# A down product moved into the last norm's wait, useless TensorE products beside it, and the root issued straight behind the variance

## The edit

The down product of batch B - 2 is cut in two: hidden groups 0 and 1 go to slot 9 of the last phase, ahead of the last batch's transpose in the same slot, and group 2 to slot 10, ahead of the gate products in slot 11; its addition goes from slot 14 to slot 11. In the last phase TensorE does 7, 2 and 4 matmuls of 256 columns on a cleared operand at the ends of slots 5, 9 and 11, into a bank that nothing reads. In the norms the power no longer waits for the negated mean, which has a semaphore of its own and is left out where VectorE normalises.

```diff
@@ -57,7 +57,7 @@
            (1, B - 2): {"oT1": (1, 4), "norm_o": (1, 4), "res": None, "res_v": (1, 4), "bn3": (1, 5), "norm3": None,
                         "rstd3": (1, 5), "norm3_v": (1, 7), "xT3": (1, 12), "hi3": (1, 11), "lo3": (1, 11), "gu0": (1, 15),
                         "gu1": (2, 2), "gu2": (2, 4), "th0": (1, 15), "th1": (2, 3), "th2": (2, 4), "hidden0": (2, 0),
-                        "hidden1": (2, 7), "hidden2": (2, 9), "dn": (2, 12), "add_dn": (2, 14)},
+                        "hidden1": (2, 7), "hidden2": (2, 9), "dn01": (2, 9), "dn": (2, 10), "add_dn": (2, 11)},
            (1, B - 1): {"oT1": (1, 4), "norm_o": (1, 4), "res": None, "res_v": (1, 5), "bn3": (1, 6), "norm3": None,
                         "rstd3": (1, 6), "norm3_v": (1, 8), "xT3": (1, 9), "hi3": (1, 9), "lo3": (1, 10), "gu0": (1, 11),
                         "gu1": (1, 11), "gu2": (1, 11), "th0": (1, 12), "th1": (1, 12), "th2": (1, 12), "hidden0": (1, 13),
@@ -71,6 +71,9 @@
            (1, B - 1): {"oT1": 7, "xT3": 3, "gu0": 0, "gu1": 1, "gu2": 3, "dn": 5}}
 
 LAST_T = (3, 4, 0, 1)
+
+
+BUSY = {5: 7, 9: 2, 11: 4}
 
 
 STAGE_A = {3: dict(bn=None, norm=None, xT=-8, q=-6, k=-5, v=-3, rot_q=-4, rot_k=-3, sq_q=-4, sq_k=-2, hi=-1, lo=1),
@@ -243,6 +246,7 @@
         s_var = [sem(f"variance_{n}") for n in range(4)]
         s_stat = [sem(f"half_stats_{n}") for n in range(4)]
         s_rstd = [sem(f"rstd_{n}") for n in range(4)]
+        s_nmn = [sem(f"mean_negated_{n}") for n in range(4)]
         s_xd = sem("normed_0_first")
         s_xn = [sem(f"normed_{n}") for n in range(4)]
         s_rot = sem("rope_sums")
@@ -420,14 +424,18 @@
                 p, chain = b % 2, s_rstd[n]
                 pool.wait_ge(s_var[n], b + 1)
                 pool.tensor_tensor(VE[:, n, p], MV[:, n, p, :, 1], EPSC[:, 0], ALU.add).then_inc(chain, 1)
-                pool.tensor_tensor(NMN[:, n, p], MV[:, n, p, :, 0], EPSC[:, 2], ALU.mult).then_inc(chain, 1)
-                pool.wait_ge(chain, 3 * b + 2)
+                pool.wait_ge(chain, 2 * b + 1)
                 pool.tensor_tensor(RS[:, n, p], VE[:, n, p], EPSC[:, 1], ALU.pow).then_inc(chain, 1)
 
             def norm(n, b):
-                p = b % 2
-                rstd(n, b)
-                pool.wait_ge(s_rstd[n], 3 * b + 3)
+                p, chain = b % 2, s_rstd[n]
+                pool.wait_ge(s_var[n], b + 1)
+                pool.tensor_tensor(VE[:, n, p], MV[:, n, p, :, 1], EPSC[:, 0], ALU.add).then_inc(chain, 1)
+                pool.tensor_tensor(NMN[:, n, p], MV[:, n, p, :, 0], EPSC[:, 2], ALU.mult).then_inc(s_nmn[n], 1)
+                pool.wait_ge(chain, 2 * b + 1)
+                pool.tensor_tensor(RS[:, n, p], VE[:, n, p], EPSC[:, 1], ALU.pow).then_inc(chain, 1)
+                pool.wait_ge(s_nmn[n], b + 1 - (EARLY if n == 0 else 0))
+                pool.wait_ge(chain, 2 * b + 2)
                 for t in range(TPB):
                     ins = pool.tensor_scalar(XN[n][p][:, t], xs[:, b * TPB + t], NMN[:, n, p, t:t + 1],
                                              RS[:, n, p, t:t + 1], ALU.add, ALU.mult)
@@ -693,7 +701,7 @@
 
             def normalise(b):
                 p = b % 2
-                dve.wait_ge(s_rstd[0], 3 * b + 3)
+                dve.wait_ge(s_rstd[0], 2 * b + 2)
                 for t in range(TPB):
                     ins = dve.tensor_scalar(XN[0][p][:, t], xs[:, b * TPB + t], MV[:, 0, p, t, 0:1], RS[:, 0, p, t:t + 1],
                                             ALU.subtract, ALU.mult)
@@ -701,7 +709,7 @@
 
             def normalise3(b):
                 p = b % 2
-                dve.wait_ge(s_rstd[3], 3 * b + 3)
+                dve.wait_ge(s_rstd[3], 2 * b + 2)
                 for t in range(TPB):
                     ins = dve.tensor_scalar(XN[3][p][:, t], xs[:, b * TPB + t], MV[:, 3, p, t, 0:1], RS[:, 3, p, t:t + 1],
                                             ALU.subtract, ALU.mult)
@@ -1055,9 +1063,9 @@
                         ins = pe.matmul(m[:, n * S:(n + 1) * S], w, XHL[c % 2][:, k], start=(k == 0), stop=(k == 1))
                 ins.then_inc(*fills(f"gu{j}", c))
 
-            def ffn1_out(c):
-                m = into("dn", c)
-                for n in range(NG):
+            def ffn1_out(c, ns):
+                m = into("dn", c) if 0 in ns else psum("dn", c)
+                for n in ns:
                     if c < B - 3:
                         pe.wait_ge(s_hgl, NG * c + n + 1)
                         parts, w = [HGL[:, k, n] for k in range(2)], WDH[:, n]
@@ -1068,7 +1076,14 @@
                         for k, part in enumerate(parts):
                             ins = pe.matmul(m[:, t * D:(t + 1) * D], part[:, t * P:(t + 1) * P], w,
                                             start=(t + n + k == 0), stop=(n == NG - 1), skip_group_check=True)
-                ins.then_inc(*fills("dn", c))
+                if NG - 1 in ns:
+                    ins.then_inc(*fills("dn", c))
+
+            def keep_busy(n):
+
+                pe.wait_ge(*emptied("oT1", B - 2))
+                for _ in range(n):
+                    pe.matmul(bank[6][:, 0:S], JUNK[:, 0, 0], JUNK[:, 1, 0:2].rearrange("q n k -> q (n k)"), start=True, stop=True)
 
             for i in range(-1, NPH + 2):
                 if i == 0:
@@ -1122,8 +1137,12 @@
                     for j in range(NG):
                         for b in due(1, f"gu{j}", i, s):
                             ffn1_in(b, j)
+                    for b in due(1, "dn01", i, s):
+                        ffn1_out(b, (0, 1))
                     for b in due(1, "dn", i, s):
-                        ffn1_out(b)
+                        ffn1_out(b, (2,) if b == B - 2 else range(NG))
+                    if i == NPH:
+                        keep_busy(BUSY.get(s, 0))
                     for b in due(1, "xT3", i, s):
                         pe.wait_ge(s_xn[3], b + 1)
                         norm_t("xT3", 3, b)
```

## The computation

```python
def _layernorm(x, axis=-1, eps=1e-05):
    m = jnp.mean(x, axis=axis, keepdims=True)
    v = jnp.var(x, axis=axis, keepdims=True)
    return (x - m) / jnp.sqrt(v + eps)
...
gate = jnp.einsum('bsd,hd->bsh', x, wg)
up = jnp.einsum('bsd,hd->bsh', x, wu)
h = jax.nn.silu(gate) * up
return jnp.einsum('bsh,dh->bsd', h, wd)
...
x = x + _L0_attn_ref(_layernorm(x, axis=-1), ...)
x = x + _L0_ffn_ref(_layernorm(x, axis=-1), ...)
x = x + _L1_attn_ref(_layernorm(x, axis=-1), ...)
x = x + _L1_ffn_ref(_layernorm(x, axis=-1), ...)
```

## The kernel as it stood

| | us |
|---|---|
| median of 3 runs | 316.78 |
| lowest, highest | 315.78, 316.92 |
| profiled execution: its time | 318.33 |
| profiled execution: its span | 316.3 |

### Profiler output for the unedited kernel

The page is one execution under the profiler, slowest core; times in us unless marked ns, Lnnn a source line. Parts: engine busy times, 40 slices in busy tenths (PEclk is TensorE's granted clock), DMA queues, the critical chain, the costliest instruction groups (busy, mean ns, idle before and its releaser), DMA issues.

```text
span 316.3 us, 8376 instructions
## 1 busy us (share of the span) xinstructions
PE 291.1 (92%) x2820; PEld 206.9 (65%) x2820; DVE 252.4 (80%) x1000; ACT 213.7 (68%) x494; POOL 177.3 (56%) x406
## 2 busy tenths in 40 slices
PE   7759699899999899999999999999999999999966
PEld 4535465577767676868776786666676666666545
DVE  7768979896978877777777777779898989896664
ACT  7472547767567858676776867688678767677911
POOL 5451667777584877777786625444545435353210
PEclk9985989999999999999999999999999999999998
DMA  6987124232213112131202121020211211000001
GB/s 188 329 183 174 46 73 118 54 100 68 73 50 118 54 52 86 51 87 39 60 25 63 38 63 27 25 61 28 59 45 47 57 27 42 27 21 1 19 17 33
DMA packets 23689, 21.57 MB, mean 68 GB/s; under 512 B 3712, under 2 KB 20608, under 8 KB 23648
## 3 DMA queue, kind: packets, MB, share of 16 engines
q1 hardware_dynamic: 23648, 21.05, 23.5%
HBM read 13.18 MB, written 7.34 MB: 65 GB/s over the span
## 4 chain that ended last, share of the span: by engine, by line
PE 53%; DVE 23%; POOL 13%; issue 6%; ACT 4%; POOLq 0%; ACTq 0%; DVEq 0%
PE bank L980 11%; DVE NM L759 7%; PE bank L954 5%; PE bank L1010 4%; PE bank L1023 4%; PE bank L930 4%; POOL XN L432 3%; PE bank L931 3%; PE bank L958 3%; PE bank L891 3%; POOL PB L471 3%; PE bank L1055 2%; POOL RS L425 2%; DVE JUNK L756 2%; PE bank L877 2%
## 5 line engine op out<-in xcount | busy, mean ns | idle before, releaser
L592 ACT ACTIVATE PB<-bank 128x384 f32<-128x384 f32 (+1 forms) x256 | 134.5, 545 | 48.3 <-PE bank L956 24.5
L759 DVE TENSOR_REDUCE NM<-bank 128x2 f32<-128x512 f32 x128 | 83.8, 683 | 19.8 <-PE bank L931 19.3
L954 PE MATMUL bank<-QS,KS 128*128 128x256 f16 x256 | 70.1, 275 | 2.3 <-ACT PB L592 1.6
L980 PE MATMUL bank<-PB,VP 128*32 128x256 f32 (+1 forms) x1024 | 61.7, 358 | 0.5 <-POOL PB L471 0.3
L756 DVE CUSTOM_DVE_ANT_0 JUNK<-bank,MSF 128x256 bf16<-128x256 f32 x128 | 53.6, 419 | 0.0
L754 DVE CUSTOM_DVE_ANT_0 JUNK<-bank,MSF 128x128 bf16<-128x128 f32 x128 | 36.3, 283 | 16.7 <-PE bank L928 16.2
L980 PEld LDWEIGHTS bank<-PB,VP 128*32 128x32 f32 x1024 | 26.7, 109 | 23.5 <-issue 9.0
L471 POOL TENSOR_SCALAR_AFFINE_SELECT PB<-PB 128x512 f32<-128x512 f32 x64 | 41.9, 654 | 0.0
L928 PE MATMUL bank<-KS,QS 96*128 96x256 f16 x128 | 36.4, 287 | 0.0
L930 PE MATMUL bank<-KS,QS 96*128 96x256 f16 x128 | 35.3, 275 | 0.4
L931 PE MATMUL bank<-KS,QS 96*128 96x256 f16 x128 | 34.6, 271 | 0.0
(11 more groups left out here) (99 smaller groups left out, 591.0 us busy)
## 6 DMA issues: line engine op xcount, KB each, us to landing
scr<-PR SPq DMA_DIRECT2D x16, 256.0 KB, 2.7
QS<-scr SPq DMA_DIRECT2D x16, 128.0 KB, 2.6
QS<-scr SPq DMA_DIRECT2D x32, 64.0 KB, 2.8
KS<-scr SPq DMA_DIRECT2D x32, 64.0 KB, 2.8
KS<-scr SPq DMA_DIRECT2D x16, 128.0 KB, 2.9
scr<-PR SPq DMA_DIRECT2D x16, 128.0 KB, 1.9
out_x<-xs SPq DMA_DIRECT2D x8, 128.0 KB, 2.0
W<-in_w SPq DMA_DIRECT2D x1, 576.0 KB, 6.4
```

The lines of the kernel that those rows point to most:

```text
L592: act.activation(PB[:, s % RING, 0:n], scored(i, s)[:, 0:n], ACT.Exp).then_inc(s_e, 1)
L759: dve.tensor_reduce(m[:, s, 0:2], o[:, :].rearrange("q (n k) -> q n k", n=2), AX.X, ALU.max, negate=True).then_inc(s_mx, 1)
L954: pe.matmul(o[:, 0:S], k[:, 0:P], q[:, :], start=True, stop=True)
L980: ins = pe.matmul(o, v, pr, start=(g % 2 == 0 and kt == 0), stop=True, skip_group_check=True)
```

## Measured

The edit hardly moved the run time (-0.43%).

The changed kernel took 315.19 us (median of 18 runs, 314.1 to 317.4) against 316.82 us before (18 runs, 315.42 to 318.47). The medians lie 1.63 us apart. The ratio, which is taken over all the runs and not from the two medians, is 0.9957, with a 95% interval of 0.9937 to 0.9978: faster by 0.4%, inside half a per cent.

The account below looks back on a forecast made before the run. The prediction took PE and its neighbours to bound the body and one dependency chain the tail. Gains of 1.15 us (tail) and 0.16 us (root), less a chance of low clock, made about 1.2 us: 315.5 us, range 314.5 to 316.5.

Parts of the forecast that it names:

- the likeliest class: Whole kernel: time within 0.5% of the kernel before, chance 0.57, against faster 0.38 and slower 0.05.
- The step that failed first: Norms: root without the negated mean ahead saves 0.16 us at the start, about 0.1 us hidden in the tail.
- The step that failed second: Tail: clock at 0.50 makes the last 12 gate products take 2.74 us; if it holds, about 1.3 us.
- The step on the queue: Tail, behind the gate products: only 4 down instructions remain, 0.53 us; 0.6 us gain expected if the clock still falls.
- The step on the delay: Tail, last transposes: products ahead hold PE until near 306.87, operand ready near 306.3, so start about 0.45 us later.
- The unfavourable outcome that I named: Tail: products ahead run longer, transposes come 1.5 us late, gate products at half clock as well, giving 317.3 us.

## Review

### Why the prediction was right in its number and wrong in its reasons

I predicted 315.5 us with a range of 314.5 to 316.5, and the changed kernel took 315.19 against 316.82 before. The direction, the range and the likeliest class (within 0.5%) held. The sum behind it did not: I put 1.15 us on the tail and 0.16 us on the earlier root, and what the runs show is nearer the other way round, about 1 us for the root and some 0.2 us for the tail. That the number came out right is luck: one term was too large by about what the other was too small.

**The main cause of the gain is the root that no longer waits for the negated mean.** With that part alone the kernel took 315.51 us against 316.69, ratio 0.9968 (0.9949 to 0.9987). With the two parts of the tail kept and only the root put back it took 316.38 us, 1.19 above the changed kernel (whose runs were made at another time). With the moved down product alone it took 316.43 against 316.69, ratio 0.9987 (0.9968 to 1.0006), and with that product and the early root together 314.97 against 316.97 (on another occasion), ratio 0.9932 (0.9906 to 0.9958), intervals that do not meet. So the early root gave 0.3%, 0.2% and 0.55% in three pairs of kernels, where the tail's parts without it gave 0.1% to 0.2% (the useless products alone: 316.40 against 316.97). That the root gains is clear of noise; that its share is larger than the tail's is the likeliest reading of these ratios and of the traces, but the intervals leave it open.

**The step that failed first: "0.16 us at the start, and about 0.1 us in the tail".** I looked at the two ends of the program and said that the change leaves the body alone, which put it at nothing there. The traces give the root four places. The first root starts 0.15 us sooner (4.53 against 4.68); whether that reaches the end cannot be seen, as the first exp scatters by 2.1 us over four traces of one kernel. In each norm that GpSimd does, the normed values come 0.05 us sooner (1.18 us behind the start of the sum instead of 1.22 or 1.23), and over eight of the 16 attention phases that reaches the end: 140.13 to 140.21 us with the early root, 140.54 to 140.65 with the late one, about 0.4 us. The last attention phase, which holds a norm whose root VectorE waits for, is 10.06 us instead of 10.21. And a fourth part lies outside the span: the time of an execution less its span has a median of 1.72 to 1.77 us in the three kernels with the early root and of 1.90 to 1.93 in those with the late one, about 0.17; what it is spent on no trace shows. The sum is 0.15 + 0.4 + 0.15 + 0.17 = 0.9 us with the first part counted, against 1.18 measured; the last 0.3 is within what the interval leaves open.

**The step that failed second: the fall of the clock was taken as a property of the kernel.** The one trace that I had showed the clock at half speed under the last gate products, and I counted on getting that back each time. Three more traces of the same kernel showed the fall once: two of four executions have it, with gate products of 2.74 us, and two do not, with 1.48 us. So the 0.93 us that the tail (last exp to final addition, 14.12 against 13.19 us) gained between the two profiled executions is not the gain of the median. Against an execution in which the clock stayed up (12.64 us) the changed tail is 0.55 us longer. At even odds some 0.2 us is left, and the timed kernels agree in size: 315.51 us with the early root alone, 315.19 with the whole change.

The mean granted clock of the timed runs bears out both the odds and that the change does act on the clock. It is 0.978 in a trace with 13.7 us at half clock, all of it at the start, and lower where the start was longer or the tail fell. At 0.977 or more were 6 of 52 runs of the kernel before, 14 of 18 of the changed kernel, and 42 of 66 over the five kernels with an edited tail. If their starts are alike, about half of the executions of the kernel before met the fall, and few of the changed kernel's did.

The Trainium skill, page "TensorE: Matmul & The Clock Gate", section "Part 1: The HAM clock gate", says that the monitor behind the clock is free-running and is not reset when a kernel starts, so that one kernel meets its steps at other points from run to run. The traces agree: the same instructions, with the same idle time of 1.6 us, met a fall in two executions of four.

**The step on the queue was not needed.** I reckoned that taking 12 down instructions out of the queue behind the gate products would bring 0.6 of the tail's 1.15 us even at a low clock. With the clock up the queue by itself costs nothing: in the kernel before at full clock the final addition comes 0.80 us behind the last hidden value, and in the changed kernel 0.81. With the useless products alone, and all 24 down instructions still in the queue, the tail was 10.75 us in a trace against 10.67 for the whole change; there, with four useless products ahead of the queue, the final addition came 1.13 us behind the last hidden value. What the shorter queue gives when the clock falls no run shows, as no trace has both.

**The step on the delay held.** I expected the transposes about 0.45 us late behind the products put ahead of them. They start 0.51 us behind their operand instead of 0.06, which is 0.45. With the clock up the moved product by itself costs the tail next to nothing (10.45 us with it alone, against 10.42 and 10.43 in the kernel before). Without the useless products the tail of the trace is 0.22 us shorter, and the kernel took 314.97 us against 316.97 before, ratio 0.9932 (0.9906 to 0.9958), an interval that overlaps that of the changed kernel.

**Smaller sizes.** The gate products at full clock took 1.47 us, not 1.3. From the last hidden value to the final addition it is 0.81 us, not 0.53. The unfavourable outcome that I named, the transposes 1.5 us late and the clock low as well, did not occur in any trace.

What stays open: that the changed kernel never meets the fall is not shown, as it has one trace, and 4 of its 18 runs have a lower mean clock that a longer start would explain as well. Each of the five kernels with an edited tail starts the last output's transposes 2.49 to 2.52 us behind the last exp, the others 2.21 to 2.23; the profile calls that idle time of TensorE "issue". All five have the function that issues the useless products, which is called in each of the 16 slots of the last phase and waits for a semaphore each time, also when it has nothing to issue. Four of these waits stand ahead of those transposes in TensorE's program, and none in the other kernels. They are the nearest cause of the 0.28 us, but no run leaves them out, so that is not shown.

### What to carry to other kernels

A root, or any small step that many norms pass through, is counted in all of them: 0.05 us in each and 0.15 at the ends outweighed a rearranged tail in these runs. Before a stretch at half clock is counted as gain, look at several executions of the unchanged kernel, for the next one may not have it. Useless products, and real ones put ahead of something critical, are priced against the execution in which the clock stays up as well: here the whole rearrangement costs 0.55 us there, about half of it ahead of the products, where the semaphore waits that came with them are suspected. A function that is called in every slot is safer if it waits only where it has something to issue.

### What the runs showed of the hardware that was not expected

- The clock at a point of the program is a matter of the execution: four traces of one kernel had 0.50, 1.00, 1.00 and 0.50 under the same 12 gate products (2.74, 1.48, 1.48 and 2.74 us). The start differs in the same way: eight instructions of the first projections took 3.63 us in one trace and 1.96 or 1.97 in the three others. That this is the clock too is inferred from the durations alone, as the windows give a granted clock of 1.00 there in all four. The first exp came between 33.00 and 35.14 us.
- Between an execution's time and its span lie 1.90 to 1.93 us with the late root and 1.72 to 1.77 us with the early one. No engine's record shows where that 0.17 us is spent.
- With four more semaphore waits ahead of them in TensorE's program, the last output's transposes start about 0.28 us later behind the last exp, in all five kernels that have these waits. That the waits take this time is not shown apart from the rest of the edits.
